# Inverse deviation in SBUF instead of PSUM, and the skip scaling issued ahead of the residual sum, in the attention stage of a four-layer kernel

**Trace summary.** How to read it: one execution, slowest core, us unless ns; L and a number is a source line. 1 busy time by engine, 2 the same in 40 slices (tenths; PEclk the granted TensorE clock), 3 DMA queues, 4 the chain that set the end, 5 groups by cost and what they waited for, 6 DMA issues and landing times. The chain is left out here.

```text
span 1780.7 us, 43798 instructions
## 1 busy us (share of the span) xinstructions
PE 1680.3 (94%) x14852; PEld 750.7 (42%) x14852; DVE 1609.2 (90%) x2492; ACT 1306.8 (73%) x2213; POOL 685.2 (38%) x702
## 2 busy tenths in 40 slices
PE   7999999999999999789999999999998899999998
PEld 3555555555554555332222224445553322222244
DVE  5899999899877999989999997679999999999975
ACT  5655566565646999889999992079998899999910
POOL 0233233323332223557676550012235576756400
PEclk9999999999999999899999999999998999999999
DMA  4000000000002444544545667524446445456678
GB/s 163 2 1 0 1 1 32 2 1 0 1 1 87 172 152 165 192 146 138 183 149 190 226 187 236 190 87 172 174 145 204 141 150 178 145 195 195 188 232 272
DMA packets 126456, 226.85 MB, mean 127 GB/s; under 512 B 35620, under 2 KB 61220, under 8 KB 117540
## 3 DMA queue, kind: packets, MB, share of 16 engines
q1 hardware_dynamic: 125912, 223.51, 38.1%
q10 hardware_dynamic: 432, 1.84, 0.3%
HBM read 141.95 MB, written 83.36 MB: 127 GB/s over the span
## 5 line engine op out<-in xcount | busy, mean ns | idle before, releaser
L1062 ACT ACTIVATE R<-q,Ast 128x512 f32<-128x512 f32 x1016 | 632.9, 709 | 34.4 <-DVE q L2084 32.1
L2084 DVE SCALAR_TENSOR_TENSOR q<-R,PS 128x512 f32<-128x512 f32 x1008 | 610.6, 680 | 9.4 <-ACT R L1062 6.4
L627 POOL TENSOR_TENSOR Uw<-Ub,rowmask 96x512 bf16<-96x512 bf16 x256 | 335.5, 1345 | 144.0 <-PE PS L1509 131.8
L1509 PE MATMUL PS<-xq,Uw 97*128 97x512 bf16 x1024 | 326.6, 391 | 46.8 <-DVE q L2084 37.4
L1526 PE MATMUL PS<-q,Wy 128*32 128x512 f32 x2016 | 280.1, 611 | 0.4 <-DVE q L2084 0.4
L1509 PEld LDWEIGHTS PS<-xq,Uw 97*128 97x128 bf16 x1024 | 84.6, 97 | 363.5 <-DVE q L2084 271.1
L1177 PE MATMUL PS<-X,Win 128*128 (+1 forms) x456 | 213.6, 606 | 0.1
L1078 PE MATMUL PS<-xn,Wl 128*128 128x512 f32 x384 | 188.0, 614 | 0.7 <-DVE xn L1648 0.7
L548 POOL TENSOR_TENSOR ex<-ex,rs 128x1024 f32<-128x1024 f32 x32 | 77.5, 2423 | 203.2 <-DVE rs L1671 203.2
L1766 DVE SCALAR_TENSOR_TENSOR acc<-xp,Wc,acc 128x512 f32<-128x512 f32 x192 | 134.6, 749 | 2.6 <-DVE eC L1888 0.2
L1177 PEld LDWEIGHTS PS<-X,Win 128*128 128x128 f32 x456 | 82.6, 191 | 92.1 <-issue 91.3
(11 more groups left out here) (183 smaller groups left out, 2630.9 us busy)
## 6 DMA issues: line engine op xcount, KB each, us to landing
xq<-xpart_d SPq DMA_DIRECT2D x384, 192.0 KB
sg_d<-sg SPq DMA_DIRECT2D x16, 1024.0 KB, 5.2
xn_d<-z SPq DMA_DIRECT2D x16, 1024.0 KB, 3.9
y_d<-ys SPq DMA_DIRECT2D x64, 256.0 KB, 3.9
xnp<-xn_d SPq DMA_DIRECT2D x16, 1024.0 KB, 8.2
sgp<-sg_d SPq DMA_DIRECT2D x16, 1024.0 KB, 11.7
xpart_d<-xh SPq DMA_DIRECT2D x16, 512.0 KB, 2.9
xpart_d<-xmi SPq DMA_DIRECT2D x16, 512.0 KB, 3.7
```

The lines of the kernel that those rows point to most:

```text
L627: pl.tensor_tensor(Uw[0:XROWS, h, w, :, :, :], Ub[0:XROWS, w, 0:N, ds(s0, CH)].rearrange("p n t -> p t n").unsqueeze(2).broadcast_to([XROW ...
L1062: act.activation((end if end and (h, t) == (1, CH - 1) else R)[:, w, :], q[:, t % 2, w, :], ACT.Relu, scale=Ast[:, h, w, t:t + 1], bias=CL ...
L1509: pe.matmul(PS[:, w, :], Uw[0:KROWS, h, w, t, :, :].rearrange("p b n -> p (b n)"), xq[0:KROWS, hb, w, s8 % XT, :], start=True, stop=True). ...
L2084: v.scalar_tensor_tensor(out=q[:, s8 % 2, w, :], in0=R[:, w, :], scalar=2 * CLIP, in1=PS[:, w, :], op0=ALU.min, op1=ALU.subtract).then_inc ...
```

**Old kernel.**

- median of 3 runs: 1782.45 us (1781.22 to 1782.5)
- profiled execution: 1782.5 us, span 1780.7 us
- PE busy: 1680.3 us (94%)
- DVE busy: 1609.2 us (90%)
- ACT busy: 1306.8 us (73%)
- POOL busy: 685.2 us (38%)
- granted TensorE clock, mean: 0.984

**Task.**

```python
x = x * s1[:, None, :]
mu = jnp.mean(x, axis=-1, keepdims=True)
var = jnp.mean(jnp.square(x - mu), axis=-1, keepdims=True)
x = (x - mu) * jax.lax.rsqrt(var + EPS_IN)
...
q = heads(jnp.einsum('bsh,oh->bso', x, q_weight) * q_dc[:, None, :])
k = heads(jnp.einsum('bsh,oh->bso', x, k_weight) * k_dc[:, None, :])
v_flat = jnp.einsum('bsh,oh->bso', x, v_weight) * v_dc[:, None, :] * s2[:, None, :]
...
attn = jax.nn.softmax(attn, axis=-1)
out = jnp.einsum('bhqk,bhkd->bhqd', attn, v)...
out = jnp.einsum('bsh,oh->bso', out, w_weight) * w_dc[:, None, :]
skip = jnp.einsum('bsh,oh->bso', skip, u_weight) * u_dc[:, None, :]
return out + skip
```

**Modification.** The Newton step's temporary and result lie in SBUF (`vare`, new, and `rstd`) instead of in PSUM; ScalarE and VectorE then read the result from SBUF. The first operation of the step still reads the variance from PSUM. On GpSimd, `skip_values` for the next group is issued ahead of the sum `t3` instead of behind it.

```diff
+        vare = sb("vare", [P, P], where=att)
...
+                if after:
+                    skip_values(it + 1, *after)
                 pl.wait_ge(t2_r, it * 2 + 2)
                 pl.tensor_tensor(t3[:, :, :], X[:, ds(g, 1), :, :].rearrange("p a c t -> p (a c) t"), t2[:, :, :],
                                  ALU.add).then_inc(t3_r, 1)
-                if after:
-                    skip_values(it + 1, *after)
...
-            def deviation_high(n, bank):
+            def deviation_high(n):
                 act.wait_ge(rstd_r, n * 3 + 3)
-                act.activation(high[:, :], PS[:, bank, 2 * P:3 * P], ACT.Copy).then_inc(hi_r, 1)
+                act.activation(high[:, :], rstd[:, :], ACT.Copy).then_inc(hi_r, 1)
...
-            def deviation_rest(n, bank):
+            def deviation_rest(n):
                 v.wait_ge(hi_r, n * 2 + 2)
-                v.scalar_tensor_tensor(out=remain[:, :], in0=high[:, :], scalar=below[0], in1=PS[:, bank, 2 * P:3 * P],
+                v.scalar_tensor_tensor(out=remain[:, :], in0=high[:, :], scalar=below[0], in1=rstd[:, :],
                                        op0=ALU.mult, op1=ALU.add).then_inc(rem_r, 1)
...
             def inverse_dev(n, bank):
                 v.wait_ge(rg_r, n * 2 + 2)
-                root(PS[:, bank, 2 * P:3 * P], PS[:, bank, 0:P], EPS_IN, rstd[:, :], PS[:, bank, P:2 * P], rstd_r, n * 3)
+                root(rstd[:, :], PS[:, bank, 0:P], EPS_IN, rstd[:, :], vare[:, :], rstd_r, n * 3)
```

More of the change, by code:

```diff
@@ L826, in body @@
                     deviation(it + 2, 6)
-                    deviation_high(it + 2, 6)
+                    deviation_high(it + 2)
                     deviation_middle(it + 2)
@@ L841, in _ @@
             deviation(0, 6)
-            deviation_high(0, 6)
+            deviation_high(0)
             deviation_middle(0)
@@ L853, in _ @@
             keys(0, 1)
-            deviation_high(1, 5)
+            deviation_high(1)
             deviation_middle(1)
@@ L1800, in body @@
                 if two is not None:
-                    deviation_rest(it + 2, 6)
+                    deviation_rest(it + 2)
                 if one:
@@ L1834, in _ @@
             inverse_dev(0, 6)
-            deviation_rest(0, 6)
+            deviation_rest(0)
             low_rows(1)
@@ L1846, in _ @@
             inverse_dev(1, 5)
-            deviation_rest(1, 5)
+            deviation_rest(1)
             queries(0, 0, 0, 1)
```

**After the run.** New time over old: 1.0055, so slower.

The kernel with the change takes 1792.86 us (median of 5 runs, 1788.26 to 1793.8), the kernel before beside it 1782.5 us (1781.22 to 1784.41). The ratio is 1.0055, 95% interval 1.0039 to 1.007: slower by 10 us. The profiled execution has a span of 1790.3 us.

What follows compares the result with a forecast made beforehand. The prediction took TensorE (PE) as full in the attention stage, so each bubble is paid whole; 18 us for the Newton step plus 7 for the delayed residual sum less 6.6 gained made 18 us, so 1800 us, range 1787 to 1818.

Steps and rivals of the forecast that it cites:

- The exclusion of the two engines: Attention stage: GpSimd and a VectorE operation with both inputs in SBUF exclude each other; a piece took 2.72 us, alone 0.82.
- The bubble per iteration: Attention's Newton step: its two-SBUF-input operation waits for GpSimd's product, rows come 1.75 us later, TensorE idles 1.3 us, 18 us over 14 iterations.
- The move of the residual sum behind the scaling of the values: Attention, GpSimd order: frees the demodulation pieces, up to 6.6 us gained, but delays the early probabilities' product, 7 us lost.
- The two terms: GpSimd's reordering: cost 0.45 x 15 = 7 us at the early probabilities, gain up to 4 x 1.65 = 6.6 us in piece iterations.
- The case that was feared: GpSimd goes straight from residual sum to next product; VectorE's early probabilities' product waits 2 us more, kernel 1825 us.
- The sum: Whole kernel: 18 + 7 - 6.6 = 18 us slower, so 1800 us; chance of slower 0.84.
- the first term: Newton step in SBUF, held by GpSimd's product: 1.3 us of TensorE bubble in each of 14 iterations, 18 us.
- the two of the move: Residual sum behind the scaling: 7 us cost at the early probabilities, up to 6.6 us gain from the demodulation pieces.
- The way to a faster kernel that was named: Attention: 128x128 steps slip between GpSimd's instructions, the sum's delay falls into slack, 6.6 us gain remains: 1776 us; faster 0.10.

**Why the forecast of a slower kernel was right, and what its parts measured.**

The main cause of the loss: the second operation of the Newton step, 128x128 on VectorE, took both inputs from SBUF after the change, started 0.1 us behind a 1.9 us GpSimd product that reads SBUF, and stood until that product was over. It lasted 1.95 us instead of 0.30 in 14 iterations, the rows built from it came 1.6 us later, and TensorE, which had only 0.43 to 0.75 us of slack, waited 0.74 to 1.03 us each time. The times that follow run from GpSimd's first product of the probabilities to its last; the stage's end itself carries up to 1.6 us of a lower granted clock in the last iteration, in some of the traces only. With GpSimd's program reordered and the step in PSUM this was 474.08 us, with the step in SBUF as well 488.93, 14.9 us longer. Putting the temporary alone back in PSUM gave 474.02 us; leaving it in SBUF and starting the GpSimd product behind the rows gave 474.08 us, with the operation at 0.29 us. Each returned the whole cost.

The exclusion of the two engines. It was forecast from the kernel before, where a demodulation piece with two SBUF inputs went from 0.82 to 2.72 us beside the residual sum on GpSimd, while an operation with one input in PSUM ran undisturbed. This held, also for an operation of 0.3 us. It works the other way as well: when VectorE was first, GpSimd's product took 2.9 us instead of 1.9. The Trainium skill, page "SBUF — State Buffer", section "Who interferes with whom", says that a VectorE instruction with two SBUF inputs contends with a GpSimd instruction that reads SBUF, since its second input comes through a shared read interface, and that one with at most one SBUF input, outside what the page calls the 2-port perf modes, does not; the trace agrees (1.95 us against 0.30 us for the same step with its temporary in SBUF and in PSUM).

The bubble per iteration. Forecast 1.3 us x 14 = 18 us; measured 1.06 x 14 = 14.9 us. This term was mis-sized. The larger part is TensorE's slack: it was read in one iteration of the second layer, 0.46 us, and used for all 14. It is 0.43 to 0.54 us in four iterations and 0.75 in the other ten, as in this one of the first layer, before, where the rows are done at 123.50 us and TensorE takes them at 124.25:

```profile
123.16 0.34 DVE L1628 SCALAR_TENSOR_TENSOR rows<-middle,masks,remain 128x128 bf16<-128x128 bf16 x1
...
124.25 0.39 PE L1114 MATMUL PS<-rows,spread 128*128 128x128 bf16 x4
```

The other part is the hold. I let the step start anew at the end of the GpSimd product and moved the rows by 1.75 us; they moved by 1.6 (1.65 us of hold). TensorE's wait was 0.95 to 1.03 us in the four iterations and 0.74 to 0.83 in the ten, against 1.3. The iterations grew by 0.15 to 0.25 us more than that wait, and one by 0.8 more; what made this remainder stays open.

The move of the residual sum behind the scaling of the values. Forecast: 7 us of cost (0.45 us in 15 iterations) against 6.6 us of gain (four iterations with a piece). The sum did end late and held the early probabilities, TensorE waiting 0.41 us. But done alone the move was a gain of 2.0 us (474.08 us against 476.11 from GpSimd's first product to its last; 1777.96 us for the kernel). The two terms are of the right kind, and the cost was too large: eight steady iterations, of both layers, rose by 0.39 us each, and the first and the last two not at all (for the last two 30.11 and 27.63 us before, 30.11 and 27.62 with the move alone). The four piece iterations fell by 1.2 to 1.3 us each, which already contains the 0.39 us. So the cost was about 12 x 0.39 = 4.7 us and the gain about 6.7, as forecast.

The case that was feared: GpSimd passes straight from the residual sum to its next product and holds VectorE for both. GpSimd did pass straight on, but it did not hold VectorE for both: the VectorE product that had been waiting since 428.87 went first, when the sum ended at 429.41, and the GpSimd instruction, started at 429.36, waited and took 2.89 us. The Trainium skill's rule on the same page and section, that issue order decides who blocks, fits that row.

The sum. Forecast +18 us, 1800 us; measured +12.8 us from GpSimd's first product to its last, +11.1 at the stage's end, and 1792.86 us for the kernel, +10.4. The excess over the 12.8 us is 18.2 - 14.9 = 3.3 us in the first term and 0.4 + 2.0 = 2.4 us in the two of the move. Of the 1.7 us between 12.8 and 11.1, about 1.6 are matmuls of the last iteration that the lower clock made longer in the trace of the kernel before (3.40 us against 1.98 for four of them, 1.09 against 0.88 for the 48 behind). The way to a faster kernel that was named, small operations slipping in between GpSimd's instructions, did not occur: in the trace after, the operation beside GpSimd's product was held in all 14 iterations.

The costs of the two parts nearly add. With the step alone the time between these products was 14.6 us longer, with the move alone 2.0 us shorter, together 12.8 us longer, where the sum is 12.6.

**What to carry to other kernels.**

Before a VectorE temporary is moved from PSUM to SBUF, look at which GpSimd instructions run beside its readers: an operation that reads two SBUF tiles can last as long as the GpSimd instruction in front of it, however small it is. One input in PSUM, or starting the GpSimd instruction some microseconds later where its consumer has room, avoids it. When the order of GpSimd's program is changed, count what its long instructions leave as well as what they newly cover, in the stage's own rows, and take a bubble's size from the hold less the slack of the consumer, read in every kind of iteration and not in one. When stages of two traces are compared, look at the granted clock in each stretch first: here a fall in one iteration of the kernel before hid 1.6 us of a 12.8 us loss.

**What was not expected of the hardware.**

Which of the two engines goes first after a hold: VectorE's waiting product went ahead of a GpSimd instruction issued directly behind another one (1.62 us for VectorE against 1.23 alone, 2.89 us for GpSimd against 1.90), so it waited for one GpSimd instruction and not for the run of them. And a hold can be partial and free: the split of the deviation, 0.34 us alone, took up to 0.64 us at the end of GpSimd's product and cost the kernel nothing that the stage's end shows (535.74 us, against 535.69 with the result in PSUM).
